# Summing two experts' rows on TensorE, and splitting the first expert's weights on VectorE

### What does this kernel compute?

```python
xn = _layernorm(x)                                    # x: 8 x 256 x 256, float32
s  = attn(xn)      # layernorm, qkv, rope, A = sum(k/|k| * v), Y = A*Q @ W_out + b_out, + xn
g  = silu(ffn(xn)) # 8 experts of width 512; each row goes to 2 of them, weighted:
                   #   acc + w[:, None] * ((silu(x @ gate.T) * (x @ up.T)) @ dp.T)
x  = x + s * g
```

### What was edited?

Three parts. The low parts of expert 0's weights are made by VectorE in six pieces, one behind each of the batches 1 to 6, in place of GpSimd; SyncE then loads expert 1's weights when these pieces are done. GpSimd makes 32 diagonal tiles (the weight of a row on the diagonal) and no longer takes part in the last pair. In the last stage TensorE multiplies the gathered rows by these tiles in float32 and adds both experts in PSUM: ScalarE's and VectorE's weighing is gone, silu reads PSUM.

```diff
+FIRST_GU = 4
 FIRST_PARTS = 6
...
-        fo = xn
+        diag = xn[:, :, :].rearrange("p t (c q) -> p t c q", c=TOPK)
+        GATES = 4
+        gate = st_gu[:, :, :].rearrange("p k c -> p (k c)").rearrange("p (n c) -> p n c", n=GATES)
...
@@ sync
+            sp.wait_ge(s_first_lo, FIRST_GU)
+            sp.dma_start(st_gu[:, :, :], w_gu[:, 1, :, :]).then_inc(s_stgu1, 16)
+            sp.wait_ge(s_first_lo, FIRST_PARTS)
+            sp.dma_start(st_dn, w_dn[:, 1, :, :]).then_inc(s_stdn1, 16)
+
             sp.wait_ge(s_scat, 16 * TOPK * NT)
             for j in range(4):
                 load(j, j % 2)
...
-            for n, k in enumerate(dve_pairs[:-1]):
-                store_pair(n, k)
-            for n, t in enumerate(on_pool):
-                sp.wait_ge(s_o_pool, n + 1)
-                sp.dma_start(outs[:, t:t + 1, :], fo[:, t:t + 1, :]).then_inc(s_ost, 16)
-            store_pair(len(dve_pairs) - 1, dve_pairs[-1])
+            for k in range(NT // 2):
+                sp.wait_ge(s_o, k + 1)
+                sp.dma_start(outs[:, 2 * k:2 * k + 2, :], ss[:, 2 * k:2 * k + 2, :]).then_inc(s_ost, 16)
@@ gpsimd
-                if e == 0:
-                    pool.wait_ge(s_first_st, 16)
-                    pool.wait_ge(s_first, FIRST_PARTS)
+                if e == 1:
+                    pool.wait_ge(s_second_st, 16)
                 else:
-                    pool.wait_ge(s_st, 16 * e)
-                    high(hi[:, e % RW, :, :], staged)
+                    pool.wait_ge(s_st, 16 * (e - 1))
+                high(hi[:, e % RW, :, :], staged)
...
+            pool.wait_ge(s_first_lo, FIRST_PARTS)
+            pool.sem_inc(s_ready, 1)
             pool.wait_ge(s_jobs, 1)
-            for e in range(E):
+            for e in range(1, E):
...
+            pool.wait_ge(s_wts, 1)
+            for t in range(NT):
+                for c in range(TOPK):
+                    ins = pool.tensor_scalar(diag[:, t, c, :], ident, wts[:, c, t:t + 1], None, ALU.mult)
+            ins.then_inc(s_diag, 1)
             stored(E - 2)
...
-            for t in on_pool:
-                pool.wait_ge(s_g, t // 2 + 1)
-                link(pool.tensor_tensor(fo[:, t, :], ss[:, t, :], fo[:, t, :], ALU.mult))
-                pool.tensor_tensor(fo[:, t, :], x_again[:, t, :], fo[:, t, :], ALU.add
-                                   ).then_inc(s_o_pool, 1)
@@ scalar
-            def weigh_first(t):
-                act.wait_ge(s_lo[t], 16)
-                act.activation(fo[:, t, :], y_lo[:, t, :], ACT.Copy, scale=wts[:, 0, t:t + 1]).then_inc(s_w1, 1)
             def gates(k):
-                act.wait_ge(s_f, 2 * k + 2)
-                act.activation(fo[:, 2 * k:2 * k + 2, :], fo[:, 2 * k:2 * k + 2, :], ACT.Silu).then_inc(s_g, 1)
+                act.wait_ge(s_f, k + 1)
+                past(act, s_o, k - GATES + 1)
+                act.activation(gate[:, k % GATES, :], bank[k][:, :], ACT.Silu).then_inc(s_g, 1)
@@ tensor
+            wait(pe, s_yo, JOBS)
+            wait(pe, s_dT, JOBS)
+            pe.wait_ge(s_sum, B)
+            pe.wait_ge(s_diag, 1)
+            for t in range(NT):
+                pe.wait_ge(s_lo[t], 16)
+                pe.matmul(bank[t // 2][:, (t % 2) * D:(t % 2 + 1) * D], diag[:, t, 0, :], y_lo[:, t, :],
+                          start=(t % 2 == 0), stop=False)
+            for t in range(NT):
+                pe.wait_ge(s_hi[t], 16)
+                ins = pe.matmul(bank[t // 2][:, (t % 2) * D:(t % 2 + 1) * D], diag[:, t, 1, :], y_hi[:, t, :],
+                                start=False, stop=(t % 2 == 1))
+                if t % 2 == 1:
+                    ins.then_inc(s_f, 1)
@@ vector
+            def first_low(n):
+                dve.wait_ge(s_first, n + 1)
...
+                dve.tensor_tensor(o, a, h.bitcast(F32), ALU.subtract).then_inc(s_first_lo, 1)
...
+                if 0 < b <= FIRST_PARTS:
+                    first_low(b - 1)
                 if b == B - 2:
                     turned(0, 0, bank[1])
...
-            def weigh_second(t):
-                dve.wait_ge(s_w1, t + 1)
-                dve.wait_ge(s_hi[t], 16)
-                dve.scalar_tensor_tensor(fo[:, t, :], y_hi[:, t, :], wts[:, 1, t:t + 1], fo[:, t, :], ALU.mult, ALU.add
-                                         ).then_inc(s_f, 1)
             def finish(k):
                 dve.wait_ge(s_g, k + 1)
                 two = slice(2 * k, 2 * k + 2)
-                link(dve.tensor_tensor(fo[:, two, :], ss[:, two, :], fo[:, two, :], ALU.mult))
-                dve.tensor_tensor(fo[:, two, :], x_again[:, two, :], fo[:, two, :], ALU.add).then_inc(s_o, 1)
+                link(dve.tensor_tensor(ss[:, two, :], ss[:, two, :], gate[:, k % GATES, :].rearrange("p (t d) -> p t d", t=2),
+                                       ALU.mult))
+                dve.tensor_tensor(ss[:, two, :], x_again[:, two, :], ss[:, two, :], ALU.add).then_inc(s_o, 1)
...
             for k in range(NT // 2):
-                weigh_second(2 * k)
-                weigh_second(2 * k + 1)
-                if k >= 1 and k - 1 in dve_pairs:
-                    finish(k - 1)
-            finish(NT // 2 - 1)
+                finish(k)
```

More of the change, by code:

```diff
@@ L32 @@
 CREDIT = 16
-POOL_PAIR = 6
 XA_PIECES = 4
+FIRST_GU = 4
 FIRST_PARTS = 6
@@ L204, in moe_mix_kernel @@
         s_stgu0 = sem("s_stgu0"); s_stdn0 = sem("s_stdn0"); s_stgu = sem("s_stgu"); s_stdn = sem("s_stdn")
+        s_stgu1 = sem("s_stgu1"); s_stdn1 = sem("s_stdn1")
         s_xg = [sem(f"s_xg{n}") for n in range(2)]
@@ L217, in moe_mix_kernel @@
         s_ready = sem("s_ready"); s_lnd = sem("s_lnd"); s_lndb = sem("s_lndb"); s_shift = sem("s_shift")
-        s_wf = sem("s_wf"); s_gsum = sem("s_gsum"); s_gc = sem("s_gc"); s_first = sem("s_first")
+        s_wf = sem("s_wf"); s_gsum = sem("s_gsum"); s_gc = sem("s_gc"); s_first = sem("s_first"); s_first_lo = sem("s_first_lo")
         s_ones = sem("s_ones"); s_fill = sem("s_fill"); s_mv = sem("s_mv"); s_std = sem("s_std"); s_nb = sem("s_nb"); s_nb1 = sem("s_nb1")
@@ L232, in moe_mix_kernel @@
         s_down = sem("s_down"); s_yo = sem("s_yo")
-        s_w1 = sem("s_w1"); s_f = sem("s_f"); s_g = sem("s_g"); s_o = sem("s_o"); s_o_pool = sem("s_o_pool")
+        s_diag = sem("s_diag"); s_f = sem("s_f"); s_g = sem("s_g"); s_o = sem("s_o")
         def wait(eng, s, n):
@@ L254, in group_of @@
             return next(n for n, g in enumerate(GROUPS) if t in g)
-        on_pool = [2 * POOL_PAIR, 2 * POOL_PAIR + 1]
-        dve_pairs = [k for k in range(NT // 2) if k != POOL_PAIR]
         block = ctx.enter_context(nc.Block())
@@ L315, in _ @@
             outs = out.rearrange("(t p) d -> p t d", p=P)
-            def store_pair(n, k):
-                sp.wait_ge(s_o, n + 1)
-                sp.dma_start(outs[:, 2 * k:2 * k + 2, :], fo[:, 2 * k:2 * k + 2, :]).then_inc(s_ost, 16)
-            for n, k in enumerate(dve_pairs[:-1]):
-                store_pair(n, k)
-            for n, t in enumerate(on_pool):
-                sp.wait_ge(s_o_pool, n + 1)
-                sp.dma_start(outs[:, t:t + 1, :], fo[:, t:t + 1, :]).then_inc(s_ost, 16)
-            store_pair(len(dve_pairs) - 1, dve_pairs[-1])
-            sp.wait_ge(s_ost, 16 * (len(dve_pairs) + len(on_pool)))
+            for k in range(NT // 2):
+                sp.wait_ge(s_o, k + 1)
+                sp.dma_start(outs[:, 2 * k:2 * k + 2, :], ss[:, 2 * k:2 * k + 2, :]).then_inc(s_ost, 16)
+            sp.wait_ge(s_ost, 16 * (NT // 2))
         @block.gpsimd
@@ L369, in high, with split_part @@
                 link(pool.tensor_tensor(out_, in_, one.broadcast_to(shape), ALU.mult))
-            def split_part(e, staged, s_first_st, s_st, hi, lo, src):
-                if e == 0:
-                    pool.wait_ge(s_first_st, 16)
-                    pool.wait_ge(s_first, FIRST_PARTS)
-                else:
-                    pool.wait_ge(s_st, 16 * e)
-                    high(hi[:, e % RW, :, :], staged)
+            def split_part(e, staged, s_second_st, s_st, hi, lo, src):
+                if e == 1:
+                    pool.wait_ge(s_second_st, 16)
+                else:
+                    pool.wait_ge(s_st, 16 * (e - 1))
+                high(hi[:, e % RW, :, :], staged)
                 link(pool.tensor_tensor(lo[:, e % RW, :, :], staged, hi[:, e % RW, :, :].bitcast(F32), ALU.subtract))
@@ L402, in ended @@
                 return pool.value_load(blk_end_i[0:1, e:e + 1], min_val=0, max_val=JOBS)
+            pool.wait_ge(s_first_lo, FIRST_PARTS)
+            pool.sem_inc(s_ready, 1)
             pool.wait_ge(s_jobs, 1)
-            for e in range(E):
+            for e in range(1, E):
                 if e >= RW:
                     pool.wait_ge(s_down, ended(e - RW) + CREDIT)
-                split_part(e, st_gu[:, :, :], s_stgu0, s_stgu, gu_h, gu_l, w_gu)
-                split_part(e, st_dn, s_stdn0, s_stdn, dn_h, dn_l, w_dn)
+                split_part(e, st_gu[:, :, :], s_stgu1, s_stgu, gu_h, gu_l, w_gu)
```

(28 more changed lines are left out.)

### Where does the old version spend its time?

How to read it: one execution, slowest core, us unless ns; L and a number is a source line. 1 busy time by engine, 2 the same in 40 slices (tenths; PEclk the granted TensorE clock), 3 DMA queues, 4 the chain that set the end, 5 groups by cost and what they waited for, 6 DMA issues and landing times.

```text
span 321.4 us, 6487 instructions
## 1 busy us (share of the span) xinstructions
PE 283.6 (88%) x1736; PEld 246.6 (77%) x1737; DVE 150.0 (47%) x359; ACT 137.4 (43%) x324; POOL 209.1 (65%) x169
## 2 busy tenths in 40 slices
PE   8898969999998999999999999999999999996000
PEld 8464858898996788989889889889889898885000
DVE  2777964766662333333333433432432333332992
ACT  3866224565455343343343343343343333433830
POOL 1980057777367993994999987916916906777741
PEclk9999987999997999999999999999999999999755
DMA  6999012223206361271171552551551234544561
GB/s 195 352 384 374 18 51 106 107 100 109 90 0 214 84 212 49 56 245 48 59 242 52 185 134 106 195 181 48 191 185 49 65 114 118 160 130 130 168 179 65
DMA packets 27679, 44.58 MB, mean 139 GB/s; under 512 B 3345, under 2 KB 22673, under 8 KB 26642
## 3 DMA queue, kind: packets, MB, share of 16 engines
q1 hardware_dynamic: 22002, 22.92, 21.8%
q0 software_dynamic: 5664, 21.50, 21.2%
HBM read 27.89 MB, written 16.52 MB: 138 GB/s over the span
## 4 chain that ended last, share of the span: by engine, by line
PE 73%; DVE 13%; ACT 5%; issue 3%; POOL 2%; DMA 1%; SPq 0%; DVEq 0%; ACTq 0%; POOLq 0%
PE bank L806 35%; PE bank L826 17%; PE bank L737 7%; PE bank L815 5%; PE bank L777 3%; PE bank L768 2%; DVE xn L1135 2%; DVE xn L1141 2%; PE bank L750 1%; POOL gu_l L379 1%; DMA xs<-in_x 1%; DVE bns L895 1%; PE bank L674 1%; PE bank L756 1%; ACT xn L629 1%
## 5 line engine op out<-in xcount | busy, mean ns | idle before, releaser
L806 PE MATMUL bank<-gu_h,parts_j 128*128 x312 | 102.6, 411 | 0.5 <-POOLq L410 0.5
L806 PEld LDWEIGHTS bank<-gu_h,parts_j 128*128 128x128 f32 x312 | 56.5, 191 | 11.7 <-issue 0.8
L806 PE MATMUL bank<-gu_l,parts_j 128*128 x156 | 62.2, 399 | 0.0
L1115 DVE TENSOR_TENSOR parts_j<-bank,parts_j 128x512 fp32r<-128x512 f32 x39 | 27.0, 692 | 69.7 <-ACT parts_j L601 69.7
L826 PE MATMUL bank<-dn_h,parts_j 128*128 x312 | 57.3, 281 | 1.6 <-DVE parts_j L1115 1.6
L826 PEld LDWEIGHTS bank<-dn_h,parts_j 128*128 128x128 f32 x312 | 50.8, 189 | 5.3 <-issue 1.8
L1110 DVE TENSOR_TENSOR work_j<-bank,work_j 128x512 f32<-128x512 f32 x39 | 27.0, 692 | 54.8 <-PE bank L806 54.8
L606 ACT ACTIVATE work_j<-bank 128x256 f32<-128x256 f32 x39 | 15.0, 384 | 87.3 <-PE bank L826 87.3
L358 POOL DMA_INDIRECT rows<-xn,slots_i x32 | 31.0, 968 | 29.8 <-DVE slots_i L1056 20.4
L369 POOL TENSOR_TENSOR gu_h<-st_gu,ones 128x2048 fp32r<-128x2048 f32 x7 | 25.2, 3595 | 32.6 <-PE bank L826 31.2
L826 PE MATMUL bank<-dn_l,parts_j 128*128 x156 | 44.2, 284 | 0.0
(11 more groups left out here) (147 smaller groups left out, 453.5 us busy)
## 6 DMA issues: line engine op xcount, KB each, us to landing
st_gu<-in_w_gu POOLq DMA_DIRECT2D x7, 1024.0 KB, 5.2
rows<-parts_j SPq DMA_DIRECT2D x1, 4992.0 KB, 21.4
work_j<-rows SPq DMA_DIRECT2D x39, 128.0 KB, 2.2
rows<-work_j SPq DMA_DIRECT2D x39, 128.0 KB, 1.7
work_j<-in_w_dn POOLq DMA_DIRECT2D x7, 512.0 KB, 4.2
work_a<-in_x POOLq DMA_DIRECT2D x4, 512.0 KB, 5.0
result<-xn SPq DMA_DIRECT2D x7, 256.0 KB, 2.4
xs<-in_x SPq DMA_DIRECT2D x3, 512.0 KB, 7.1
```

The costliest lines, as they stand in the source:

```text
L806: ins = pe.matmul(bank[2 * up + u][:, :], a[:, u, k, :], c, start=(n == 0), stop=(n == 3 * KD - 1))
L1115: dve.tensor_tensor(dT_l[:, u, :, :], bank[4][:, :], dT_h[:, u, :, :].bitcast(F32), ALU.subtract).then_inc(s_dT, 1)
```

### What were the times without the change?

| what | value |
|---|---|
| median of 3 runs | 323.68 us |
| the profiled execution | 323.24 us, span 321.4 us |
| mean granted TensorE clock | 0.952 |
| PE busy | 283.6 us, 88% of the span |
| POOL busy | 209.1 us, 65% |
| DVE busy | 150.0 us, 47% |
| ACT busy | 137.4 us, 43% |
| the chain that ended last | PE 73%, DVE 13%, ACT 5%, issue 3%, POOL 2% |

### What happened to the run time?

Run time went up by 2.7%.

The changed kernel took 332.19 us (median of 4 runs, 331.03 to 333.01) against 323.37 us before: a ratio of 1.0274, interval 1.0219 to 1.0329. The profiled execution took 331.03 us with a span of 328.2 us; the one before took 323.24 with 321.4. The unchanged kernel's median was 321.44 and 321.57 us in the later comparisons, so ratios are used across them. A ratio is taken from the runs at undisturbed speed within one comparison, and can differ by up to 0.4% from the quotient of the two medians beside it.

The account below looks back on a forecast made before the run. It took TensorE to bound the kernel from attention to the last expert block, then a ScalarE and VectorE chain. 323.7 + 5.0 (boundary) + 0.8 (end) = 329.5 us, 8 in 10 between 326.0 and 332.5.

Parts of the forecast that it names:

- The boundary: Between attention and experts: first block's rows wait behind the sixth low part and 512 KB of weights; first product +5.0 us.
- A landing at 100.5: Between attention and experts: first block's rows arrive already at 100.5, so the cost there is 3.3 us.
- the way to no loss: Strongest case for not slower: rows land at 100.5, f32 products cost half, last stage 2.8 us earlier; total 324.2 us.
- the weights' earlier readiness: Before the first expert product: low parts ready sooner on VectorE, but products still follow the mixing matmuls; at most 0.5 us gained.
- The end: Last stage: 16 f32 products on TensorE at about 0.45 us, then eight pairs on VectorE; 316.4 against 315.6, +0.8 us.
- Products at half that price: Last stage on TensorE: f32 products cost half of what was assumed, so the kernel's last stage is 2.8 us earlier.
- the one on GpSimd: Before the gathers: 32 diagonal products fall mostly in idle time, may delay gathers some us, about to where VectorE is anyway.

### Why the prediction held in its total and missed in its last stage

The change made the kernel 2.7% slower, 8.8 us between medians, for two reasons of placement, each confirmed by moving it alone. The loads of the first blocks' rows stood behind SyncE's waits for VectorE's low parts and behind a 512 KB load: TensorE stood idle for 5.84 us, and with the row loads put first the ratio to the kernel before fell from 1.0274 to 1.0153. And GpSimd's 32 diagonal products, 18.59 us, stood ahead of its gathers, which then came 10 us later against the last block: with these products made behind the weight splits of experts 4 to 7 the ratio was 1.0105. With both moved, the kernel took 318.96 us against 321.44, a ratio of 0.9907.

Point by point, against a forecast of 329.5 us and a measured 332.19:

- The boundary was put at +5.0 us: rows issued behind the sixth low part and 512 KB of weights. The traces show +5.2 us. Of the idle time of 5.84 us, 2.0 went when the rows were put ahead of the 512 KB alone, and all of it when they were also put ahead of the wait. In the kernel with only the diagonals moved, whose attention stage ran at the clock of the kernel before, the turn started at 102.38 us and the first expert product at 105.14; the prediction had put the rows' landing at 102.2 and the product at 104.7. A landing at 100.5, which it kept open as part of the way to no loss, did not come. That the weights' earlier readiness gains at most 0.5 us there also held: with the rows first, turn to first product took 3.41 us, as before (3.38).
- The end was put at +0.8 us, from a first pass of TensorE of 16 f32 products at about 0.45 us, and then eight pairs on VectorE at 1.41. As a chain this was right: the first pass took 7.17 us (16 products at 0.448), and with the gathers out of the way the stretch from the last block's result to VectorE's end was 20.0 us against 19.7 before. Products at half that price, the other part of the way to no loss, are excluded by the 0.448. The Trainium skill, FP8 and Floating Point Precision, TensorE Precision Notes, says that true FP32 takes four passes through the array; 4 x 256 columns at the granted full clock of 2.4 GHz come to an estimate of 0.427 us, with which the trace's 0.448 agrees within 5%.
- The step that failed is the one on GpSimd: that its 32 diagonal products would "fall mostly in idle time" and might delay the gathers "by some us, about to where VectorE is anyway". The prediction gave the diagonals no price. They took 0.58 us each, 18.59 in all, for an idle time of 8.46. The last gather came 10.7 us later against the last block's result, and the stretch from that result to VectorE's end became 27.0 us: the end took 7.0 us more than with the gathers out of the way. A row of the kernel before would have given the price. It is from the groups by line (count, busy us, mean ns, idle before):

```profile
L342 POOL TENSOR_SCALAR xn<-xs,mv,rst 128x256 f32<-128x256 f32 x12 | 14.5, 1222 | 6.7 <-DVE nb L906 6.7
```

  Half of 1222 ns times 32 is 19.6 us, 11 more than the idle time. The operation matters as well as the engine: scaled by elements from GpSimd's subtraction of 128x2048 (4598 ns), the 32 would come to an estimate of 9.2 us, half of what they took. The 16 higher gathers follow each other at 1.25 us or more, so nothing behind them could take that up. The Trainium skill, GPSIMD Engine Reference, section 3.1, puts an elementwise add of 2048 float32 elements at 4497 ns on GpSimd, 1.96 times VectorE's; the trace of the kernel before shows 4598 ns for the subtraction of that size on GpSimd, 2% more.
- A second term was missing, with the other sign: that GpSimd no longer computes at the end. The prediction took the way from VectorE's last end to the end of the program as unchanged; it went from 5.8 to 2.6 us. With GpSimd's last pair given to VectorE in the old kernel, and nothing else changed, the time fell to 317.32 us against 321.57, a ratio of 0.9910, and the span ended 2.6 us behind VectorE. With a memset of 0.11 us added late on GpSimd to the kernel with the row loads and the diagonals both moved, the ratio rose from 0.9907 to 1.0064 and the span ended 5.7 us behind VectorE.

So the last stage and the end of the program gave +7.3 - 3.2 = +4.1 us in place of +0.8. The two missing terms partly cancelled, and that the total came out within 2.7 us of the forecast is in part luck. With the boundary that makes +9.3, next to 8.8 measured. The profiled execution of the changed kernel also gained 2.7 us from a higher granted clock between 44 and 54 us (1.00, against 0.66 before), which is not in this sum: in eight traces that clock was 0.66, 0.83 or 1.00, and 0.66 and 0.83 were seen with either attention code. What sets it from one execution to the next is open.

In times the two moves add up: 6.0 us for the row loads alone and 6.4 on top of the other move, 6.9 for the diagonals alone and 7.3 on top, 13.2 together. In ratios they do not (1.2% and 1.7% alone, 3.7% together), since the kernel before took 323.37 us in the comparison with the changed kernel and 321.44 in the comparison with the moves; whether the changed kernel would also have run faster in the second one was not measured. What GpSimd does in the 6.9 us behind its last late work isn't shown by any row.

### What carries over to other kernels?

A wait put into a queue that issues in program order delays all that stands behind it: before a load is moved there, look up when the next issue in that queue went out and who reads it first. Work put into an engine's idle time has to be priced by a row of that engine and operation, and compared with the idle time, not with the span's average. At the end of a program, ask which engine finishes last and what each one's finish costs: here giving GpSimd nothing to compute in the last stage was worth about 3 to 4 us by itself, while the new last stage with its gathers in time was 0.3 us longer than the old one up to VectorE's last step.

### What did the runs show of the hardware?

- The program ended about 7 us behind GpSimd's last late work where that was what held it: 314.37 to 321.4 us with its last pair, 313.65 to 320.5 us with a lone memset. Otherwise it ended 2.6 us behind VectorE's last step, which released a store of 256 KB. In the kernel with row loads and diagonals moved GpSimd's last work was a gather that ended at 306.11, 11.8 us ahead of the end; in the changed kernel it was one that ended at 320.38, 7.8 us ahead.
- Beside GpSimd's two-input work VectorE's steps of the last pair took 1.81 us for two and 1.23 us for one; without it 0.87 and 0.69.
- TensorE's f32 products ran at a granted clock of 1.00 from 299 to 306 us, and while it waited for gathers the clock fell: 0.84 from 306 to 318, when it was busy for 7.64 of 12 us, and 0.50 from 318 to 323.6. A single product (two records) took 0.70 us at the full clock and 1.22 at half.
- From 44 to 54 us, in the attention stage, the granted clock fell to half for up to about 7 us in seven of the eight traces, and stayed at 1.00 in the eighth. TensorE's work ahead of the turn ended at 93.68 us in that one and at 94.16 to 96.61 in the others.
